# Values, scores and feed-forward products of two lanes on four 64x64 quarters of TensorE

**Profiler page.** How to read it: one execution, slowest core, us unless ns; L and a number is a source line. 1 busy time by engine, 2 the same in 40 slices (tenths; PEclk the granted TensorE clock), 3 DMA queues, 4 the chain that set the end, 5 groups by cost and what they waited for, 6 DMA issues and landing times.

```text
span 440.7 us, 7111 instructions; the slowest of 8 cores (436.4 to 440.7 us)
## 1 busy us (share of the span) xinstructions
PE 298.9 (68%) x2402; PEld 189.1 (43%) x2402; DVE 272.3 (62%) x1101; ACT 174.3 (40%) x318; POOL 232.3 (53%) x414
## 2 busy tenths in 40 slices
PE   0024394797697697796659879873997947687750
PEld 0013373674574573683436445632572622132210
DVE  7350525777778777969964788679457372624440
ACT  1003144335445434443406455444436633445340
POOL 5888888888888888888887885000000000000000
PEclk9998687689899899988859999987799977889695
DMA  5135102101100000000005235411241451377587
GB/s 146 20 103 198 51 10 95 53 18 41 51 8 14 4 5 7 4 7 5 5 4 145 62 88 131 107 47 23 70 116 50 112 170 46 77 236 210 166 268 234
DMA packets 17498, 35.33 MB, mean 80 GB/s; under 512 B 7247, under 2 KB 9601, under 8 KB 17334
## 3 DMA queue, kind: packets, MB, share of 16 engines
q1 hardware_dynamic: 11296, 26.32, 21.3%
q10 hardware_dynamic: 2070, 7.52, 5.2%
q0 software_dynamic: 4096, 1.04, 1.6%
HBM read 12.42 MB, written 25.60 MB: 86 GB/s over the span
## 4 chain that ended last, share of the span: by engine, by line
PE 34%; POOL 27%; DVE 21%; issue 7%; ACT 5%; DMA 2%; SPq 1%; POOLq 0%; DVEq 0%
POOL s_tokens L1079 17%; PE po L513 7%; POOL s_tokens L1087 5%; POOL s_tokens L1089 5%; PE pl L434 3%; ACT s_outs L527 3%; PE pl L513 3%; PE pl L575 2%; PE pl L614 2%; PE pl L605 2%; PE pm L622 2%; PE pl L682 2%; PE pr L564 2%; DVE s_bn L833 2%; PE pl L687 1%
## 5 line engine op out<-in xcount | busy, mean ns | idle before, releaser
L1079 POOL DMA_INDIRECT s_tokens<-in_item_emb,s_idx_all x128 | 137.4, 1073 | 24.7 <-issue 5.4
L527 ACT ACTIVATE s_outs<-po 128x500 f32<-128x500 f32 (+1 forms) x57 | 31.6, 608 | 52.8 <-PE po L513 51.5
L1087 POOL TENSOR_TENSOR s_tokens<-s_tokens,s_pos 128x64 f32<-128x64 f32 x128 | 47.3, 369 | 3.5
L1089 POOL TENSOR_TENSOR s_tokens<-s_tokens,s_kept_all 128x64 f32<-128x64 f32 x128 | 42.4, 332 | 10.0
L434 PE MATMUL pl<-s_ident,s_work 128*128 128x128 f32 x192 | 31.1, 306 | 17.4 <-DVE s_work L849 7.6
L513 PE MATMUL po<-s_embT,s_hid 64*64 64x500 f32 (+1 forms) x248 | 35.7, 639 | 1.2 <-DVE s_hid L491 0.8
L434 PEld LDWEIGHTS pl<-s_ident,s_work 128*128 128x128 f32 x192 | 23.4, 155 | 28.7 <-issue 14.5
L833 DVE BATCH_NORM_STATS2 s_bn<-s_tokens 128x6 f32<-128x64 f32 x128 | 17.3, 208 | 29.5 <-POOL s_tokens L1089 29.4
L853 DVE BATCH_NORM_STATS2 s_bn<-pl 128x6 f32<-128x64 f32 x128 | 19.1, 214 | 12.6 <-PE pl L434 12.6
L301 PE MATMUL po<-s_ident,s_outs 128*128 128x128 f32 (+1 forms) x100 | 20.1, 364 | 10.0 <-DMA s_outs<-in_out_emb 8.3
L310 ACT ACTIVATE s_embT<-po 128x512 f32<-128x512 f32 (+1 forms) x25 | 14.4, 587 | 27.9 <-PE po L301 16.7
(11 more groups left out here) (231 smaller groups left out, 626.2 us busy)
## 6 DMA issues: line engine op xcount, KB each, us to landing
out_scores<-s_outs SPq DMA_DIRECT2D x96, 250.0 KB, 3.6
s_outs<-in_out_emb ACTq DMA_DIRECT2D x12, 512.0 KB
s_tokens<-in_item_emb,s_idx_all POOLq DMA_INDIRECT x128
s_S<-in_const ACTq DMA_DIRECT2D x1, 1025.0 KB, 7.6
out_scores<-s_outs SPq DMA_DIRECT2D x8, 125.0 KB
s_work<-in_ids SPq DMA_DIRECT2D x16, 4.0 KB
s_last_i<-in_ids SPq DMA_DIRECT2D x8, 0.1 KB
s_outs<-in_out_emb ACTq DMA_DIRECT2D x1, 106.0 KB
```

The lines of the kernel that those rows point to most:

```text
L527: m = nc.scalar.activation(to, banks[b + odd][:, 0:w], ACT.Copy)
L1079: nc.gpsimd.indirect_dma_start(out=tokens[:, q, t, :], out_offset=None, in_=item_emb, in_offset=bass.IndirectOffsetOnAxis(ap=idx_all[:, i: ...
L1087: nc.gpsimd.tensor_tensor(here, here, pos[:].unsqueeze(1).broadcast_to([P, PER, D]), ALU.add).then_inc(pos_added, 1)
L1089: nc.gpsimd.tensor_tensor(here, here, bc(kept_all[:, j * PER:(j + 1) * PER]), ALU.mult).then_inc(seq_made, 1)
```

**Old kernel.**

| | us |
|---|---|
| median of 3 runs | 445.94 (442.88 to 446.47) |
| profiled execution, its own time | 442.45 |
| its span, slowest core (2) | 440.7 |
| spans of all cores | 436.4 to 440.7 |
| PE / DVE / ACT / POOL busy | 298.9 / 272.3 / 174.3 / 232.3 |
| mean granted TensorE clock, core 2 | 0.875 |

**Computes.**

```python
mask = (input_ids != NUM_ITEMS).astype(jnp.float32)[..., None]
seq = (item_emb[input_ids] + pos_emb[None]) * mask
for i in range(2):
    x = _layernorm(seq, ln1_g[i], ln1_b[i])
    q = x
    x = _mha(q, seq, Wq[i], bq[i], Wk[i], bk[i], Wv[i], bv[i])   # one head, causal, key and query masks
    x = _layernorm(x + q, ln2_g[i], ln2_b[i])
    res = x
    x = jax.nn.relu(x @ W1[i] + b1[i]) @ W2[i] + b2[i]
    seq = (x + res) * mask
seq_emb = _layernorm(seq, lnf_g, lnf_b)[:, -1, :]
return seq_emb @ out_item_emb.T
```

**Change tried.** The softmax weights of a lane are evicted as they are into one 128x512 tile (`PT`) by one instruction, in place of two into `BLK`. Weights times values multiplies one user at a time on a 64x64 quarter of the array: row half by user, column half by `ab ^ v`. With that the two users of a tile end in the banks of the two lanes, and the residual reads and writes the lanes by user. The score steps of the two lanes alternate, lane 1 with its column halves exchanged (the key mask selector and the query mask rows of lane 1 are exchanged with them). The two feed-forward products use the 64x64 diagonal blocks alone, four matmuls on four quarters for two lanes. In all of these PE waits for both lanes before the first matmul.

```diff
--- before.py
+++ after.py
@@ -112,9 +112,16 @@
         XN = [tiles(i) for i in (2, 3, 10, 11)]
         KT = [slot(i) for i in (4, 5, 8, 9)]
         QT = [slot(i) for i in (6, 7, 12, 13)]
-        BLK = [sb(f"BLK{v}", [P, TILES, P]) for v in range(WIDE)]
+        PT = [sb(f"PT{v}", [P, 512]) for v in range(WIDE)]
         VG = sb("VG", [P, LANES, PAIRS, P])
         RES = [VG[:, u].rearrange("p x f -> p (x f)") for u in LN]
+        def by_user(rows, s):
+            return rows.rearrange("p w (x s i) -> p s (w x) i", s=2, i=S)[:, s]
+        def res_of(g, s):
+            return by_user(VG[:, g * WIDE:(g + 1) * WIDE].rearrange("p w x f -> p w (x f)"), s)
+        def hats_of(g, s):
+            at = (6, 12)[g]
+            return by_user(work[:, at:at + WIDE, :], s)
         S2 = sb("S2", [P, 2 * LANES, 512])
         S2T = [S2[:, u, :] for u in LN]
         S2Nb = sb("S2Nb", [P, WIDE, 512])
@@ -140,7 +147,8 @@
         sz = {k: sb("sz_" + k, [P, LANES, 2, TILES]) for k in
               ("sum", "diff", "m2", "rho", "tmp", "rstd")}
         st = {k: sb("st_" + k, [P, LANES, TILES]) for k in
-              ("max", "den", "rden", "rq", "qs", "qsr", "qtok", "qrow")}
+              ("max", "den", "rden", "rq", "qs", "qsr", "qrow")}
+        qtok = sb("st_qtok", [P, LANES + 1, TILES])
         kflag = [sb(f"kflag{g}", [P, LANES, 32]) for g in GR]
         kflagT = [sb(f"kflagT{g}", [P, P], BF16) for g in GR]
         XLM = sb("XLM", [P, D])
@@ -202,7 +210,7 @@
                      + [(name, v) for v in range(WIDE) for name in ("den", "rden", "rq", "prob")]
                      + each("res1", "bn2") + each("cen2", "hat2", "seq2") + [("last", 0), ("last", 1)])
         act_steps = (each("keyT", "qT") + [("kflagT",)] + each("g")
-                     + each("v", "exp") + [(h, v) for v in range(WIDE) for h in ("pA", "pB")] + each("yT", "hT", "s2N"))
+                     + each("v", "exp") + each("pT", "yT", "hT", "s2N"))
         pe_steps = each("keyT", "hatT") + [("kflagT",)] + each("g", "v") + [("qs",)] + each("s", "pT", "pv", "xtok", "yT", "h", "o", "s2N")
         DZ = [Steps(dve_z[g], norm_steps("") + [("kflag",)]) for g in GR]
         DY = [Steps(dve_y[g], norm_steps("")) for g in GR]
@@ -242,7 +250,7 @@
         ids_last = ids.rearrange("(n u t s) j -> u s t n j", u=LANES, t=TILES, s=2)
         def bc(ap, w=D):
             return ap.unsqueeze(2).broadcast_to([ap.shape[0], ap.shape[1], w])
-        zeros = [bd["m"], bd["w1"], bd["w2"], bdv, bdg, bd["w1b"], bd["w2b"], last_i, G2B, bv3, BLK[0], BLK[1], P2T,
+        zeros = [bd["m"], bd["w1"], bd["w2"], bdv, bdg, bd["w1b"], bd["w2b"], last_i, G2B, bv3, P2T,
                  kflag[0], kflag[1], LT, X2]
         CLEARED = len(zeros) + 1
         CLEARED_ALL = CLEARED + 2 * LANES
@@ -373,8 +381,14 @@
                 dve.wait_ge(const_in, 16)
                 at = 0
                 for name, tile in CW:
-                    if name != "ident":
-                        nc.vector.tensor_copy(tile[:], cstage[:, at:at + tile.shape[1]]).then_inc(const_set, 1)
+                    here = cstage[:, at:at + tile.shape[1]]
+                    if name == "ksel":
+                        nc.vector.tensor_copy(tile[0:32], here[0:32]).then_inc(const_set, 1)
+                        for ab in range(2):
+                            nc.vector.tensor_copy(tile[32:64].rearrange("p (x a i) -> p a x i", a=2, i=S)[:, ab],
+                                                  here[32:64].rearrange("p (x a i) -> p a x i", a=2, i=S)[:, 1 - ab]).then_inc(const_set, 1)
+                    elif name != "ident":
+                        nc.vector.tensor_copy(tile[:], here).then_inc(const_set, 1)
                     at += tile.shape[1]
             def weights(step):
                 bv = row0[:, 2, :]
@@ -422,7 +436,7 @@
             engine.wait_ge(loaded, 16 * LOADS)
             engine.wait_ge(cleared, CLEARED_ALL)
             engine.wait_ge(set_act, SET_ACT)
-            engine.wait_ge(const_set, len(CW) - 1)
+            engine.wait_ge(const_set, len(CW) - 1 + 2)
             engine.wait_ge(set_dve, SET_DVE)
             engine.wait_ge(idflag_made, 1)
         def sequence_made(engine, n, u):
@@ -569,12 +583,18 @@
                 end_pe(pe, end, "fin")
             if second is not None:
                 for v, u in lanes2:
-                    pe.wait_ge(act_g[g2], AL[g2].at(n2, "pB", v))
-                    for t in range(TILES):
-                        ab, x = t % 2, t // 2
-                        m = nc.tensor.matmul(pl[u][64 * ab:64 * ab + 64, x * P:(x + 1) * P], VG[:, u, x, D * ab:D * ab + D], BLK[v][:, t, :],
-                                             start=True, stop=True, skip_group_check=True)
-                    m.then_inc(pe_g[g2], 1)
+                    pe.wait_ge(act_g[g2], AL[g2].at(n2, "pT", v))
+                for v, u in lanes2:
+                    for x in range(PAIRS):
+                        for ab in range(2):
+                            at = x * P + D * (ab ^ v)
+                            for s in range(2):
+                                h = slice(64 * s, 64 * s + 64)
+                                m = nc.tensor.matmul(pl[lanes2[s][1]][64 * ab:64 * ab + 64, (v * PAIRS + x) * S:(v * PAIRS + x + 1) * S],
+                                                     VG[h, u, x, D * ab:D * ab + D], PT[v][h, at:at + S],
+                                                     start=True, stop=True, skip_group_check=True)
+                                if (v, x, ab) == (WIDE - 1, PAIRS - 1, 1):
+                                    m.then_inc(pe_g[g2], 1)
             multiply(pe, point("b"))
             if first is not None:
                 for v, u in lanes:
@@ -597,7 +617,7 @@
             multiply(pe, point("c"))
             if second is not None:
                 for v, u in lanes2:
-                    pe.wait_ge(dve_g[g2], DL[g2].at(n2, "res1", v))
+                    pe.wait_ge(dve_g[g2], DL[g2].at(n2, "res1", WIDE - 1))
                     turn(pl[u], RES[u]).then_inc(pe_g[g2], 1)
             if first is not None:
                 for v, u in lanes:
@@ -607,6 +627,16 @@
                 pe.wait_ge(act_row, AR.at(done, "a2T"))
                 nc.tensor.matmul(pr[:, P:P + D], rT[:], wv2[:], start=True, stop=True).then_inc(pe_row, 1)
             multiply(pe, point("d"))
+            def quarters(ready, w, of):
+                for v, u in lanes2:
+                    pe.wait_ge(act_g[g2], AL[g2].at(n2, ready, v))
+                for ab in range(2):
+                    h = slice(64 * ab, 64 * ab + 64)
+                    for v, u in lanes2:
+                        to = 64 * (ab ^ v)
+                        m = nc.tensor.matmul(pl[u][to:to + 64, :], bd[w][h, h], of[u][h, :], start=True, stop=True, skip_group_check=True)
+                        if ab == 1:
+                            m.then_inc(pe_g[g2], 1)
             def values(v, u):
                 pe.wait_ge(act_g[g], AL[g].at(n, "g", v))
                 nc.tensor.matmul(pl[u][:], ones_b[:], bv3[:], start=True, stop=False, skip_group_check=True)
@@ -622,23 +652,27 @@
                         m = nc.tensor.matmul(pm[:, at:at + 2], KT[u][:, x * P:(x + 1) * P], bdg[:],
                                              start=True, stop=True, skip_group_check=True)
                 m.then_inc(pe_g[g], 1)
-            def scores(v, u):
-                pe.wait_ge(act_g[g], AL[g].at(n, "v", v))
-                nc.tensor.matmul(pl[u][:], maskid[:], later[:], start=True, stop=False, skip_group_check=True)
-                for x in range(PAIRS):
-                    nc.tensor.matmul(pl[u][:, x * P:(x + 1) * P], ksel[32 * v:32 * v + TILES, x * P:(x + 1) * P],
-                                     kflagT[g][32 * v:32 * v + TILES, :], start=False, stop=False, skip_group_check=True)
+            def scores():
+                for v, u in lanes:
+                    pe.wait_ge(act_g[g], AL[g].at(n, "v", v))
+                    nc.tensor.matmul(pl[u][:], maskid[:], later[:], start=True, stop=False, skip_group_check=True)
+                    for x in range(PAIRS):
+                        nc.tensor.matmul(pl[u][:, x * P:(x + 1) * P], ksel[32 * v:32 * v + TILES, x * P:(x + 1) * P],
+                                         kflagT[g][32 * v:32 * v + TILES, :], start=False, stop=False, skip_group_check=True)
                 for k in range(TILES):
                     for ab in range(2):
                         h = slice(64 * ab, 64 * ab + 64)
-                        m = nc.tensor.matmul(pl[u][h, k * S:(k + 1) * S], G[v][h, k * S:(k + 1) * S], KT[u][h, k * S:(k + 1) * S],
-                                             start=False, stop=(k == TILES - 1), skip_group_check=True)
-                m.then_inc(pe_g[g], 1)
+                        for v, u in lanes:
+                            to = 64 * (ab ^ v)
```

(38 more changed lines are left out.)

**Forecast.** The prediction took GpSimd's gathers to bound the kernel up to 143 us, then the halves, PE first. Per half -1.0 - 2.2 + 0.3 + 1.8 = -1.1 us, -5.5 us over five, gave 440.5 us, range 433 to 448.

**Effect.** Slower: a run takes 2.2% more time than it did.

The changed kernel took 455.77 us (median of 4 runs, 453.75 to 457.58), the kernel before 446.19 us (median of 4) in the same comparison: ratio 1.0217, 95% interval 1.0139 to 1.0295. It is slower, by 1.4 to 3.0%. All eight cores are slower in the profiled executions: their spans lay between 436.4 and 440.7 us and now lie between 443.9 and 451.8 us, and the median of the eight went from 437.9 to 447.9 us. With any of these kernels some executions run with one die slower than the other; the ratios leave them out.

What follows compares the result with a forecast made beforehand.

Steps and rivals of the forecast that it cites:

- the earlier eviction of the softmax weights: Each half: ScalarE evicts the weights in two instructions instead of four, lanes ready about 1.2 us earlier, counted as minus 1.0 us.
- the feed-forward products on quarters: Each half: four quarters at once halve each product's 1.72 or 3.23 us of PE, about minus 2.2 us for both.
- the halves behind 143 us: About five second parts, about 40 us apart, after GpSimd's gathers stop leading; only they can pay, minus 1.1 us each.
- weights times values and nothing for the scores: Each half: 64 small instructions replace 32, 2.2 us at 35 ns against 1.90 us, so plus 0.3 us; scores unchanged.
- the coupling: Each half: PE's products, the residual and the transposes wait for both lanes, plus 1.8 us, about three 591 ns evictions.
- The prediction's own way to a slower kernel: Small matmuls at 60 ns, lost lane overlap 3 us: each half plus 1.7 us; chance 0.14 for slower by over 1%.

**Why the prediction was wrong.**

The prediction was 440.5 us, the measured time 455.8 us. The step that failed is the gain: 1.0 us a half for the earlier eviction of the softmax weights and 2.2 us a half for the feed-forward products on quarters. Neither showed. What remained is the price of the change, and the main cause of the longer time is the lockstep of the two lanes: PE waits for both where it waited for one, and lane 1's score steps stand ahead of the item-table work. Put alone into the kernel before, with every matmul in its old shape, it made the kernel slower by 3.2% (458.05 against 444.01 us, ratio 1.0321, interval 1.0229 to 1.0413), as much as the whole change or more (ratio 1.0217). With the feed-forward products and the scores back lane by lane and in their old order, and the quarters of weights times values, their single eviction and the residual by user kept, the ratio was 1.0025 (0.9944 to 1.0106).

The quarters do two things in the changed kernel: they shorten PE's steps, and they lower the clock, which lengthens the others. The lockstep without the quarters is as slow as the lockstep with them (intervals 1.0229 to 1.0413 and 1.0139 to 1.0295), so the two come near to cancelling; neither was measured by itself.

Point by point:

- That only the halves behind 143 us can change the time, and not the part where GpSimd's gathers lead: right in place, wrong in sign. The kernels are 0.6 us apart at 145 us and 11 us at the end.
- Minus 1.0 us a half for the earlier eviction of the softmax weights: nothing was there to gain. On the page before, the idle time ahead of weights times values (L575) is 0.0 us, since PE reaches it after other work that lasts longer:

```profile
L575 PE MATMUL pl<-s_BLK,s_VG 128*64 128x128 f32 x256 | 21.3, 336 | 0.0
```

  ScalarE's busy time fell from 18.9 to 9.4 us for this step, and PE gained nothing by it at this wait.
- Plus 0.3 us a half for weights times values and nothing for the scores, at 35 ns an instruction: the pace was mis-sized. The 35 ns were those of the scores (1.01 us for 29); weights times values had taken 59 ns each (1.90 us for 32). Four quarters run at 17 ns an instruction at full clock, 1.09 us for 64, so the first saves 0.8 us of PE and the scores of two lanes about 1.0 us. This error made the change look worse than its steps are, so it does not explain a slower kernel.
- Minus 2.2 us a half for the two feed-forward products, by halving 1.72 and 3.23 us: the main miss. One product for two lanes on four quarters took 1.09 us at full clock (at 261 us) and 1.92 us at low clock (at 296 us), so at full clock it saved 0.6 us and not the 0.9 us of a halving, and no time was gained. With the products whole again and everything else kept, the two waits for both lanes too, the kernel took 453.25 and 454.58 us, and with the quarters 453.75 to 457.1 us. What the products gave up in busy time (35.2 to 22.8 us in all), PE largely spent waiting for the Relu of the second lane: 14.1 us instead of 5.8 us. And 1.92 us at low clock, where the kernel before had 1.72 us at full clock at 287 us, is no gain at all.
- Plus 1.8 us a half for the coupling, that is the waits for both lanes: seen, at 1.8 us or more. In the run with the lockstep alone the kernel took 14.0 us more, 2.8 us for each of five halves; by the median of the eight cores' spans it took some 9 us more (437.9 to 440.1 us before, 446.4 to 447.8 us then), which is the 1.8 us. The forecast of 1.8 us had no term for the moved scores, which this run holds too, and three times an eviction's length was a yardstick, not a count of waits. The moved steps had covered ScalarE's work: lane 1's scores stood between the item work and the rows' product (L691 below), and when they had moved ahead PE waited for ScalarE's two evictions and rT. The chain of the changed kernel shows it at 335 us:

```profile
333.93 1.09 PE pl L667 x64
...
335.98 1.10 ACT s_outs L541 x2
337.08 0.14 ACT s_rT L770
...
338.22 1.06 PE pr L691 x8
339.29 1.90 PE pl L448 x8
341.18 1.72 PE po L527 x8
```

  In the kernel before, lane 1's scores stand right ahead of the first product for the rows (L654), and no step of ScalarE lies between them. The two steps behind the rows' product take 1.02 and 1.00 us:

```profile
326.92 1.08 PE pl L634 x32
328.00 0.43 PE pm L654 x2
...
328.88 1.06 PE pr L659 x8
329.95 1.02 PE pl L434 x8
330.97 1.00 PE po L513 x8
```

- No term at all for the clock: the second give-back. The three changed kinds of PE steps shrank by 26.5 us of busy time, and PE's whole busy time stayed at 299 us. The granted clock went from 0.875 to 0.773 on that core. The last two lines of the changed kernel's chain above (1.90 and 1.72 us for unchanged steps, at clocks of 0.50 and 0.58, where the kernel before has 1.00) are what it costs: 1.6 us there. The fall goes with the quarters: with the lockstep alone and every matmul in its old shape the cores' clocks were 0.843 to 0.886, with all the quarters 0.773 to 0.815. The Trainium skill, "TensorE: Matmul & The Clock Gate", Part 1, says that the throttled state is the default and that activity releases it. The kernel before agrees in its own stretch behind an idle PE (0.00 us busy from 220 to 225 us, then clock 0.50 from 225 to 230 us). But the clock is not the main cause. The lockstep alone lost 3.2% at nearly the old clock. With extra matmuls put between the waits for the two lanes the clock rose to 0.824 to 0.857 and the kernel took 466.9 us; those matmuls cost PE 43.6 us on core 2, so that run does not price the clock.
- The prediction's own way to a slower kernel, "near 454 us", came close to the measured time, in part by luck. One of its two reasons, weight loads that slow small matmuls to 60 ns, is refuted by 17 ns; the other, the lanes' lost overlap at 3 us a half, is the cause.

What stays open: how the loss is divided between the waits of the products and the place of the scores. With the products alone back lane by lane the ratio was 1.0179, with the scores alone 1.0177, and both intervals overlap with the changed kernel's; with both it was 1.0025. So either of the two is enough to keep most of the loss. What the lower clock costs in all was not measured. Why the slowest core of the run with the lockstep alone lost 14 us and the median core some 9 us is not explained either.

**What to carry to other kernels.**

Packing the work of two lanes into one burst makes each lane wait for the slower one: in a pipeline whose matmuls of one lane run under the other engines' steps for the other lane, first count what each wait would become (here 5.8 to 14.1 us), and only then what the burst saves. A saving in PE's busy time shortens the kernel only where PE is what the others wait for. Before counting an earlier release as a gain, read how long the very group that it releases sat idle (0.0 us here). And before moving a step ahead in an in-order queue, look at what it covers where it stands.

**What was not expected of the hardware.**

- 64x64 matmuls on four quarters: 64 float32 instructions of 64 columns in 1.09 us, 17 ns each, weight loads included; 34 ns each for the same shape on two quarters (32 in 1.08 us). With 512 columns eight instructions took 1.09 us, against 1.72 us for the four whole-array instructions that they replace.
- A core's granted clock can fall by a tenth (0.875 to 0.773) with the engine's busy time unchanged at 299 us, since the busy time is then made of slower steps.
- Extra matmuls that kept PE busy for 43.6 us on core 2 raised the changed kernel's clocks from between 0.773 and 0.815 to between 0.824 and 0.857, and cost only 11 us: PE's whole busy time rose by 20.7 us.
